# Two graph layers on one core: first batch over six PSUM banks, tail by output halves, attention of a period in four pieces

## The diff under test

The preparation of the first batch uses six banks, among them four of the attention's. Eight products into a bank come first on TensorE. `x` of batch 0 is loaded in whole tiles by two queues ahead of the weight. VectorE copies and scales the second half of the batch's tiles. In period 0 each probability transpose is issued one step later, and the blocks of the adjacency are transposed by a table: one block in period 0, and two in the last step of periods 1 to 4. The two attention halves in a period, three pieces each of 12, 6 and 14 and of 12, 14 and 6 column groups, become two pieces each, of 18 and 14 and of 16 and 16; period 0 keeps three. In the tail the columns of the last batch's adjacency are loaded so that each half of the product holds half of the output rows; the projection of batch 6 comes after the last attention, and its normalisation after that of batch 7's first layer.

```diff
+    turns = []
+    done = 0
+    for k in range(B * T):
+        j, i = k // T, k % T
+        n = 0 if k < T - 1 else 2 if 1 <= j <= 4 and i == T - 1 else 1
+        turns.append(range(done, done + n))
+        done += n
+    rest = range(done, B * T)
...
+    for b, item in (("e", ("xT", 0, 0)), ("u", ("xT", 0, 1)), ("h0", ("xp", 0, 0)), ("h1", ("xp", 0, 1)), ("h2", ("gram", 0, 0)),
+                    ("e", ("xpT", 0, 0)), ("u", ("xpT", 0, 1)), ("h0", ("y", 0, 0)), ("h1", ("y", 0, 1)),
+                    ("h2", ("xsT", 0, 0)), ("h3", ("xsT", 0, 1))):
...
+    for b, item in (("s0", ("w", B - 2, 0)), ("s1", ("w", B - 2, 1)), ("u", ("n", B - 1, 0)), ("e", ("n", B - 1, 1)),
+                    ("h0", ("w", B - 1, 0)), ("h1", ("w", B - 1, 1))):
...
             def load_quad(n):
                 j, c = n // Q, n % Q
+                if j == B - 1:
+                    for u in range(2):
+                        first = (c % 2 * 2 + u) * QN + c // 2 * P
+                        for q in (0, 2, 1, 3):
+                            sp.dma_start(adj_quad[q * S:(q + 1) * S, n % QUAD, u],
+                                         adj[j, first:first + P, q * QN:(q + 1) * QN]
+                                         .rearrange("(b r) k -> r b k", r=S)).then_inc(quad_in[n % QUAD], 16)
+                    return
...
-            load_x(sp, 0, 0)
+            load_x(sp, 0, (0, 2))
...
             def project(j, half):
-                taken(("n", j, 0))
-                taken(("n", j, 1))
+                taken(("n", j, half))
+                if j < B - 1:
+                    taken(("n", j, 1 - half))
+                if j == B - 2:
+                    pe.wait_ge(leaky_ready, B * T)
+                if j == B - 1:
+                    pe.wait_ge(h_taken, B * 2)
...
+            for n in range(8):
+                pe.matmul(bank["e"][:, 0:P], ident[:], ident[:], start=True, stop=True)
             for g in range(2):
                 prep_xT(0, g)
             pe.wait_ge(wa_in, 16)
             for g in range(2):
                 prep_xp(0, g)
+            prep_xpT(0, 0)
             prep_gram(0)
-            for g in range(2):
-                prep_xpT(0, g)
+            prep_xpT(0, 1)
...
                         if old:
-                            attend(j - 1, 1, 0, 12)
+                            attend(j - 1, 1, 0, 18)
...
                         if old:
-                            attend(j - 1, 1, 12, 18)
+                            attend(j - 1, 1, 18, C)
...
                     if i == 2:
-                        if old:
-                            attend(j - 1, 1, 18, C)
                         if nxt:
                             prep_xpT(j + 1, 0)
                             prep_xpT(j + 1, 1)
...
                     if i == 4:
                         if nxt:
                             prep_y(j + 1, 1)
-                        attend(j, 0, 0, 12)
+                        if old:
+                            attend(j, 0, 0, 16)
                         if last:
                             project(j - 2, 1)
                     if i == 5:
-                        attend(j, 0, 12, 26)
+                        if old:
+                            attend(j, 0, 16, C)
+                        else:
+                            attend(j, 0, 0, 12)
...
                     if i == 6:
                         if old:
                             aggregate(j - 1, 0, HT, T)
-                        attend(j, 0, 26, C)
+                        else:
+                            attend(j, 0, 12, 22)
...
-                    if i == 7 and old:
-                        aggregate(j - 1, 1, 0, T)
+                    if i == 7:
+                        if old:
+                            aggregate(j - 1, 1, 0, T)
+                        else:
+                            attend(j, 0, 22, C)
+            attend(B - 1, 1, 0, C)
             for half in range(2):
                 project(B - 2, half)
-            attend(B - 1, 1, 0, C)
...
+            load_x(act, 0, (1, 3))
             act.dma_start(wa_sb[:], w_a).then_inc(wa_in, 16)
-            load_x(act, 0, 1)
-            for g in range(2):
-                take_xT(0, g)
-            for g in range(2):
-                take_xp(0, g)
+            take_xT(0, 0)
+            take_xp(0, 0)
+            take_xpT(0, 0)
             take(("gram", 0, 0), gram[:])
-            for g in range(2):
-                take_xpT(0, g)
-            for g in range(2):
-                scale_xp(0, g)
+            scale_xp(0, 0)
...
+            take(("xT", 0, 1), xp_t[:, HT:T, :])
+            take(("xp", 0, 1), xp[:, HT:T, :])
+            take(("xpT", 0, 1), xp_t[:, HT:T, :])
             for g in range(2):
                 norm_squares(0, g)
             row_mask(0, 0)
+            dve.wait_ge(rmag_ready, 2)
+            for r in range(HT, T):
+                last = nc.vector.tensor_scalar(xp[:, r, :], xp[:, r, :], rmag[:, r:r + 1], None, ALU.mult)
+            last.then_inc(xs_second, 1)
...
+                    if j == 0 and i > 0:
+                        transpose_p(j, i - 1)
                     if i == 7:
                         finish_attention(j, 0)
-                    if j * T + i >= LAG:
-                        transpose_adj(j * T + i - LAG)
-                    transpose_p(j, i)
+                    for m in turns[j * T + i]:
+                        transpose_adj(m)
+                    if j > 0 or i == T - 1:
+                        transpose_p(j, i)
```

More of the change, by code:

```diff
@@ L30, in gnn_kernel @@
     QUAD = 2
-    LAG = 3
     def first_row(t):
         return (t % HT) * QN + (t // HT) * P
-    uses = {"e": [], "u": []}
-    for b, item in zip("eueueueueue", (("xT", 0, 0), ("xT", 0, 1), ("xp", 0, 0), ("xp", 0, 1), ("gram", 0, 0), ("xpT", 0, 0),
-                                       ("xpT", 0, 1), ("y", 0, 0), ("y", 0, 1), ("xsT", 0, 0), ("xsT", 0, 1))):
+    uses = {b: [] for b in ("e", "u", "h0", "h1", "h2", "h3", "s0", "s1")}
+    for b, item in (("e", ("xT", 0, 0)), ("u", ("xT", 0, 1)), ("h0", ("xp", 0, 0)), ("h1", ("xp", 0, 1)), ("h2", ("gram", 0, 0)),
+                    ("e", ("xpT", 0, 0)), ("u", ("xpT", 0, 1)), ("h0", ("y", 0, 0)), ("h1", ("y", 0, 1)),
+                    ("h2", ("xsT", 0, 0)), ("h3", ("xsT", 0, 1))):
         uses[b].append(item)
@@ L58, in gnn_kernel @@
             uses["u"].extend((("n", j - 1, 0), ("n", j - 1, 1)))
-    for b, item in zip("ueueue", (("w", B - 2, 0), ("w", B - 2, 1), ("n", B - 1, 0), ("n", B - 1, 1), ("w", B - 1, 0), ("w", B - 1, 1))):
+    for b, item in (("s0", ("w", B - 2, 0)), ("s1", ("w", B - 2, 1)), ("u", ("n", B - 1, 0)), ("e", ("n", B - 1, 1)),
+                    ("h0", ("w", B - 1, 0)), ("h1", ("w", B - 1, 1))):
         uses[b].append(item)
     place = {item: (b, n) for b in uses for n, item in enumerate(uses[b])}
+    turns = []
[6 more added lines that the diff above has]
+    rest = range(done, B * T)
     with ExitStack() as ctx:
@@ L113, in gnn_kernel @@
         h_ps = psum("h_ps", [P, Q, 512])
-        bank = {"e": psum("bank_e", [P, 512]), "u": psum("bank_u", [P, 512])}
+        bank = {"e": psum("bank_e", [P, 512])[:], "u": psum("bank_u", [P, 512])[:]}
+        for a in range(Q):
+            bank[f"h{a}"] = h_ps[:, a, :]
+        for a in range(2):
+            bank[f"s{a}"] = s_ps[:, a * 512:(a + 1) * 512]
         wa_in, w1_in, b0_in, b1_in = sem("wa_in"), sem("w1_in"), sem("b0_in"), sem("b1_in")
@@ L118, in gnn_kernel @@
         quad_in = [sem(f"quad_in{r}") for r in range(QUAD)]
-        x_in = [[sem(f"x_in{r}_{g}") for g in range(2)] for r in range(RING)]
+        x_in = [sem(f"x_in{r}") for r in range(RING)]
         rep_in = [sem(f"rep_in{g}") for g in range(Q - 1)]
@@ L143, in gnn_kernel @@
         out_ready = sem("out_ready")
-        rmag_ready, xs_ready = sem("rmag_ready"), sem("xs_ready")
+        rmag_ready, xs_ready, xs_second = sem("rmag_ready"), sem("xs_ready"), sem("xs_second")
         rtotal_ready = sem("rtotal_ready")
@@ L156, in columns, with quad_count, load_x @@
             return flat[:, j % 2].rearrange("p (q t i) -> p t q i", q=Q, t=T)[:, g * HT:(g + 1) * HT]
[L158 to L162, removed]
+        def quad_count(n):
+            return sum(Q * 16 if r < (B - 1) * Q else 2 * Q * 16 for r in range(n % QUAD, n + 1, QUAD))
+        def load_x(eng, j, groups):
+            for q in groups:
+                eng.dma_start(x_nat[q * S:(q + 1) * S, j % RING, :, 0:F], rows(x, j, q, 0, T)).then_inc(x_in[j % RING], 16)
         @block.sync
@@ L186, in store_out @@
                 for q in range(Q):
-                    sp.dma_start(rows(out, j, q, half * HT, (half + 1) * HT), z[q * S:(q + 1) * S, half * HT:(half + 1) * HT, :]).then_inc(out_done[half], 16)
-            load_x(sp, 0, 0)
+                    src = x1b if j == B - 1 else z
+                    sp.dma_start(rows(out, j, q, half * HT, (half + 1) * HT), src[q * S:(q + 1) * S, half * HT:(half + 1) * HT, :]
```

(77 more changed lines are left out.)

## The computation

```python
def _L0_gnn_ref(x, adj, W_a, bias):
    Xp = jnp.einsum('bnf,fo->bno', x, W_a)
    A = jnp.einsum('bno,bmo->bnm', Xp, Xp)
    mag = jnp.linalg.norm(A, axis=2, keepdims=True)
    A = A / (mag * jnp.swapaxes(mag, 1, 2))
    e = jnp.where(A >= 0, A, NEG_SLOPE * A)
    att = jnp.where(adj > 0, e, MASK_VAL)
    att = jax.nn.softmax(att, axis=2)
    h = jnp.einsum('bnm,bmf->bnf', att, x) + bias
    return jax.nn.elu(h)

def _L1_gnn_ref(x, adj, weight, bias):
    support = jnp.einsum('bni,io->bno', x, weight)
    out = jnp.einsum('bnm,bmo->bno', adj, support)
    return out + bias

x = _layernorm(x + _L0_gnn_ref(x, adj, L0_gnn_W_a, L0_gnn_bias), axis=-1)
x = _layernorm(x + _L1_gnn_ref(x, adj, L1_gnn_weight, L1_gnn_bias), axis=-1)
```

## Where the time went without the edit

| | before |
|---|---|
| time, median of 3 runs | 473.57 us |
| time of the profiled execution | 472.01 us |
| span of its trace | 470.2 us |
| TensorE (PE) busy | 423.0 us, 90% |
| VectorE (DVE) busy | 372.5 us, 79% |
| ScalarE (ACT) busy | 258.8 us, 55% |
| GpSimd (POOL) busy | 99.5 us, 21% |
| TensorE busy, 0 to 26 us | 13.8 us of 26 |
| TensorE busy, 26 to 68 us | 32.9 us of 42 |
| TensorE busy, 166 to 222 us | 54.8 us of 56 |
| VectorE busy, 166 to 222 us | 49.8 us of 56 |
| TensorE busy, 450 to 470.2 us | 9.0 us of 20.2 |

### Profiler output for the unedited kernel

How to read it: one execution, slowest core, us unless ns; L and a number is a source line. 1 busy time by engine, 2 the same in 40 slices (tenths; PEclk the granted TensorE clock), 3 DMA queues, 4 the chain that set the end, 5 groups by cost and what they waited for, 6 DMA issues and landing times.

```text
span 470.2 us, 13182 instructions
## 1 busy us (share of the span) xinstructions
PE 423.0 (90%) x5440; PEld 322.2 (69%) x5440; DVE 372.5 (79%) x848; ACT 258.8 (55%) x425; POOL 99.5 (21%) x161
## 2 busy tenths in 40 slices
PE   4587879999998999999998999999998999699981
PEld 3475769765977669765977679676977676675731
DVE  0248898987889978998889978998989979977803
ACT  2455665473664765566655666566755655354332
POOL 0100001140102501134102600134112610132242
PEclk9889989999999999999999999999999999799997
DMA  8992787989399959988499959978599749935011
GB/s 235 239 260 93 160 246 172 229 225 272 77 237 230 239 166 204 241 212 244 128 247 230 235 152 213 265 190 236 140 235 236 189 142 231 242 68 135 14 34 45
DMA packets 89212, 89.21 MB, mean 190 GB/s; under 512 B 6721, under 2 KB 80961, under 8 KB 89153
## 3 DMA queue, kind: packets, MB, share of 16 engines
q1 hardware_dynamic: 88432, 88.04, 75.7%
q10 hardware_dynamic: 720, 0.33, 0.2%
HBM read 84.15 MB, written 4.19 MB: 188 GB/s over the span
## 4 chain that ended last, share of the span: by engine, by line
PE 64%; DVE 21%; issue 6%; ACT 6%; POOL 1%; DMA 1%; ACTq 0%; DVEq 0%; POOLq 0%
PE h_ps L327 19%; PE bank_u L341 16%; PE s_ps L305 5%; PE s_ps L307 5%; PE s_ps L306 5%; DVE score L660 4%; DVE p_t L670 4%; PE bank_e L267 3%; ACT score L471 3%; PE bank_e L290 2%; PE bank_e L258 2%; DVE adj_t L682 2%; DVE square L693 2%; PE bank_e L354 2%; PE bank_u L354 1%
## 5 line engine op out<-in xcount | busy, mean ns | idle before, releaser
L660 DVE CUSTOM_DVE_ANT_0 score<-score,maskadd 128x1024 f32<-128x1024 f32 x64 | 78.2, 1221 | 47.9 <-ACT score L471 47.8
L475 ACT ACTIVATE score<-score,neg_max 128x1024 f32<-128x1024 f32 x64 | 73.6, 1150 | 74.9 <-DVE neg_max L660 74.9
L341 PE MATMUL bank_u<-adj_t,x 128*128 128x512 f32 x240 | 107.0, 593 | 1.6 <-ACT x L497 1.4
L471 ACT ACTIVATE score<-s_ps 128x1024 f32<-128x1024 f32 x64 | 65.4, 1022 | 66.0 <-PE s_ps L307 65.6
L327 PEld LDWEIGHTS h_ps<-x_rep,p_t 32*128 32x128 f32 x3072 | 91.0, 188 | 13.4 <-issue 12.6
L327 PE MATMUL h_ps<-x_rep,p_t 32*128 32x129 f32 x3072 | 98.2, 275 | 1.0 <-issue 1.0
L670 DVE STREAM_TRANSPOSE p_t<-score 128x1024 f32<-128x1024 f32 x64 | 77.6, 1212 | 4.3 <-ACT score L475 3.7
L341 PEld LDWEIGHTS bank_u<-adj_t,x 128*128 128x128 f32 x240 | 44.8, 190 | 50.6 <-issue 46.4
L682 DVE STREAM_TRANSPOSE adj_t<-adj_quad 128x1024 f32<-128x1024 f32 x64 | 78.8, 1233 | 0.2
L305 PE MATMUL s_ps<-xs_hi 128*128 128x512 f32 x128 | 60.7, 474 | 5.7 <-DVE xs_lo L701 4.5
L588 POOL TENSOR_SCALAR var_eps<-mv 128x4 f32<-128x4 f32 x32 | 10.2, 317 | 221.0 <-DVE mv L711 220.7
(11 more groups left out here) (68 smaller groups left out, 473.5 us busy)
## 6 DMA issues: line engine op xcount, KB each, us to landing
adj_nat<-in_adj_dram SPq DMA_DIRECT2D x64, 512.0 KB, 6.3
adj_quad<-in_adj_dram SPq DMA_DIRECT2D x128, 256.0 KB, 5.0
x_rep<-in_x_dram SPq DMA_DIRECT2D x96, 128.0 KB, 5.7
out_dram<-z SPq DMA_DIRECT2D x64, 64.0 KB, 1.8
x_nat<-in_x_dram SPq DMA_DIRECT2D x60, 64.0 KB, 4.1
x_nat<-in_x_dram ACTq DMA_DIRECT2D x4, 64.0 KB, 2.7
b_sb<-in_L_gnn_bias_dram SPq DMA_DIRECT2D x2, 64.0 KB, 7.5
wa_sb<-in_L_gnn_W_a_dram ACTq DMA_DIRECT2D x1, 64.0 KB, 2.5
```

Of the source, the lines that this page charges most:

```text
L341: mm = pe.matmul(dst[:], x1[:, m, :], adj_t[:, (j * 2 + half) % RING, m, :], start=(m == 0), stop=(m == T - 1))
L471: nc.scalar.activation(score[:, i % 2], s_ps[:], ACT.Prelu, alpha=SLOPE).then_inc(leaky_ready, 1)
L475: nc.scalar.activation(score[:, i % 2], score[:, i % 2], ACT.Exp, scale=-1.0, bias=neg_max[:, j % 2, i:i + 1]).then_inc(exp_ready, 1)
L660: nc.vector.tensor_tensor_reduce(score[:, i % 2], score[:, i % 2], maskadd[:, i % 2], -1.0, TOP, ALU.add, ALU.min, neg_max[:, j % 2, i:i + ...
```

## Forecast, written ahead of the run

TensorE was taken to set the pace, with VectorE's gapless 11.7 us from step 2's maximum fixing the next attention's start. 473.6 + 13 - 3.9 - 5 - 3 gave near 475; predicted 475.0 us, range 467.5 to 480.

## Measured

Change in run time: +1.8%.

The changed kernel takes 481.44 us (median of 4 runs, 480.82 to 486.14) and the kernel before 473.11 us (median of 4, 471.74 to 473.73). The ratio is 1.0185 with a 95% interval of 1.0148 to 1.0222: it is slower by 8.3 us. The span of the profiled execution goes from 470.2 to 480.3 us (its own time is 482.05 us).

A forecast was written before the change was run, and what follows sets the result against it.

The forecast's parts named there:

- The loss in the full periods: Periods 1 to 7: plus 2 us in each of five full periods, 2.5 in period 1, some 0.5 in the last, about plus 13.
- The rival: Periods: slack of VectorE and ScalarE takes up the moved piece, at most 0.5 us lost each, 464 to 466 us; faster 0.36.
- The first step that failed: Period 4: counted as one of five full periods, each plus 2 us from the moved 14-column piece.
- The second step that failed: First batch and period 0: minus 3.9 us from earlier first scores, and about minus 5 us in period 0.
- The head's term: First batch: six banks, shared copies and scaling, and x loaded first bring first scores from 24.1 to about 20.2, minus 3.9 us.
- Period 0: Period 0, paced by VectorE: four adjacency transposes (1.24 us each) leave and exponential waits of 1.2 us go, about minus 5 us.
- The tail: After the last period: attention starts 2.9 us earlier, 2.1 let through, and the last projection's 0.85 us wait goes: minus 3 us.

## Review

### Why the prediction was wrong in size and right in its mechanism

The prediction had 475.0 us, with a range of 467.5 to 480: 13 us lost in the periods and 11.9 us gained in the first batch, period 0 and the tail. Measured are 481.4 us, 1.4 above the range. The loss came for the reason given; what failed is the gains, of which about half came, and one period that lost 4.6 us more than forecast. That it came out slower was luck in part: with the gains as forecast, 12.1 us of loss and 11.9 of gain would have been a tie.

**The main cause.** The kernel is 8.3 us slower because the 14-column piece of the attention, 3.4 us of TensorE's work, was moved from behind the scores of a period's step 2 to ahead of them. With that one piece put back in its old place, and nothing else changed, the kernel took 466.7 us instead of 481.4. From these scores to the start of the next attention half it takes 14.45 us in a middle period of the kernel before, of the changed one, and of the kernel before with the four pieces alone. VectorE's in-order work sets that: its instructions from the maximum of step 2 to the end of the fourth transpose take 11.7 us and follow each other with no gap in the traces of these three kernels. When that chain was made 0.42 us shorter, by moving an addition ahead of the maximum, the distance fell by 0.42 us, to 14.03. Work ahead of these scores pushes the whole chain back; work behind them had been done in its shadow. The four pieces alone made the kernel before 12.1 us slower (472.2 to 484.2), and putting the six pieces back made the changed kernel 15.3 us faster (481.4 to 466.1). Since the kernel with the one piece put back still had four pieces of the same sizes, their number and size are not the cause.

**The loss in the full periods, forecast at 2 us each (3.4 us of slip, less 0.3 for each of two openings of pieces and 0.77 for a wait that goes): right.** With the four pieces alone, the time up to the scores of step 2 grew by 3.1 us, the rest shrank by 1.2, and each of five periods grew by 1.9. Period 1 was forecast at 2.5 and grew by 1.3 there and 2.0 in the changed kernel; period 7 at 0.5, and grew by 0.1.

**The rival, that slack in VectorE and ScalarE would take up the moved piece and leave 464 to 466 us: wrong.** TensorE's waits in periods 1 to 6 rose from 7.5 to 25.8 us. The largest of them, 2.55 us a period for a bank that VectorE had not read yet, looks like a cause of its own and is not one. With the addition that frees the bank moved ahead of the maximum that wait was gone, and the kernel gained 1.8 us instead of 12: TensorE waited 1.35 us for another bank and 1.42 us for the transpose in the same stretch.

**The first step that failed: period 4 as one of five equal periods.** The forecast gave it the +2 us of the others and put a pause that is no wait for data at nothing; it grew by 6.6. TensorE stands still there in the middle of an attention piece with its operands ready, and a VectorE instruction that takes 1.2 us elsewhere takes 2.59. Timeline of the changed kernel:

```profile
268.46 0.49 PE L363 MATMUL h_ps<-x_rep,p_t 32*128 32x129 f32 x3 [2.12 <-issue]
...
272.01 2.59 DVE L714 CUSTOM_DVE_ANT_0 score<-score,maskadd 128x1024 f32<-128x1024 f32 x1 [2.49 <-ACT score L523]
```

In the 2.3 us before this gap, packets of the queues that carry instructions run among the loads that fill the DMA engines (queue, kind: packets, MB, share of 16 engines):

```profile
q1 hardware_dynamic: 238, 0.52, 86.6%
q8 instruction: 1, 0.02, 3.1%
q14 instruction: 1, 0.01, 1.0%
```

The Trainium skill, page "Runtime: NRT & Kernel Launch", section "Instruction fetch mechanics", says that each engine's sequencer fetches its next block of code over a DMA queue of its own, and calls the cost mostly hidden. The trace fits the first part, and a gap of 2.12 us would not be hidden. In the three variants with such a pause in period 4 a packet of the same queue (q8, 0.02 MB) also starts within 1 us of the pause: at about 258.2, 267.5 and 273.4 us, with the pauses from 257.3, 267.4 and 273.3. But there are 43 of these packets in a run, most of them with no pause beside them; that the gap is a late block of code stays a guess, and no run isolated it. What the runs did show is when it comes. With the transposes of the adjacency back on the old schedule, and so the adjacency loads let go at other times, period 4 took 54.8 us; with the new schedule and the piece in its old place it still took 58.2; with the new schedule and all six pieces 54.5. So each such trace had the new schedule and the four pieces together; why they meet in a pause stays open.

**The second step that failed: head and period 0, forecast at -8.9 us together, measured at -4.3.** The head's term had the first scores at 20.2 us; they came at 22.6 (24.1 before). It took for granted that the weight would be there, and the weight was now issued behind `x` and beside the first adjacency rows: it landed 6.9 us after its issue (2.5 us before the change), and TensorE waited 2.20 us for it. So the first product with the weight started at 8.57 us, against 8.25 before the change. The granted clock then fell for what followed. These are windows of the changed kernel (us, TensorE busy, granted clock, DMA share, GB/s), the wait and the products behind it:

```profile
core 0: us, PE busy (x), PEclk, DMA share, GB/s
...
6.40:8.60 2.20, 0.03 (x1) 0.94 1.10 283
...
9.30:12.50 3.20, 3.20 (x20) 0.62 1.14 224
```

Before the change the same work had the full clock, and so it had in the kernel before with the four pieces alone (second line):

```profile
7.40:12.00 4.60, 3.89 (x20) 1.00 1.15 277
...
8.70:13.00 4.30, 4.26 (x20) 1.00 1.13 267
```

From 9.3 to 12.5 us the mean granted clock was 0.62, so most of it ran at the lower level (1.2 GHz), and the first products with the weight took 3.56 us for both halves, against 3.04 us (8.25 to 11.29) before the change; the clock is worth 0.5 us here. Even the 1.5 us gained is a lucky reading: in four more traces of kernels with this head and these loads the first scores start at 23.5 to 25.7 us, and in a second trace of a kernel with the old head at 25.8. Before the change TensorE also waited at this point, for `x`, and kept its clock: 1.42 us in the kernel before, 2.21 us with the four pieces alone. Loading the weight first did not mend it: the last quarter of `x` then landed at 12.1 us instead of 5.3, and the kernel took 490.3 us. The Trainium skill, page "DMA: Bandwidth & Descriptors", section "Issuing engines are not separate DMA queues", says that DMAs of all issuing engines run on the same 16 engines and interleave. The traces agree: that quarter, issued on ScalarE's queue together with the first adjacency rows on SyncE's, took 10.4 us to land, and the one issued just ahead of it 3.4 us. Period 0 gained 2.8 us where 5 were forecast. The forecast had let most of the four removed transposes of the adjacency (1.24 us each) through. With the four put back in period 0 by the old schedule, it took 37.1 us instead of 36.3: in one trace they are worth 0.8 us together, so that is the term that was too large. The steps took 4.1 to 5.0 us after the change, with ScalarE's copies and scaling between the exponential and the next slope; whether these hold them no run isolated.

**The tail, forecast at -3: measured at -3.8.** The attention of the last batch began right behind the last product instead of 2.9 us later, and all of that came through, not 2.1, because the projection of batch 6 moved into a stretch in which TensorE had idled for 1.44 us. No run took the tail's changes apart. From there to the last projection it ran without a gap.

**The sum.** The parts that the runs separate are +12.1 for the four pieces alone and -6.0 for the rest alone, +6.1 together; measured is +8.3. The 2 us between are near what period 4 takes only where both meet: it grew by 6.6 us in the changed kernel, by 1.9 with the four pieces alone and by 1.9 with the rest alone, where TensorE also pauses once for 1.4 us. The forecast had +13 and -11.9. In the two profiled executions the difference is 9.0 us more than forecast, and each of the two failed steps holds 4.6 us of that: the gains of head and period 0 that did not come, and the extra of period 4.

### What to carry to other kernels

Filler between two dependent stages isn't worth the same everywhere: find the event from which another in-order engine runs without a gap to the next thing that the busy engine needs, and keep filler behind that event, not ahead of it. A wait that appears inside such a stretch only shows where the idle time has come to lie; before mending it, compare the distance between the two ends of the stretch in both traces. At a kernel's start, count the operand that lands last: what was issued beside the first large load came 7 to 10 us later, in both orders tried. An order in which everything that the first products need goes out ahead of that load was not tried here; it is what these runs suggest.

### What the runs showed of the hardware that was not expected

Issue order in the first 1.6 us decided 6.8 us. A quarter of `x` (128 KB) issued on ScalarE's queue at about 1.6 us, with 1 MB of adjacency issued on SyncE's queue from 1.64 us, took 10.4 us to land; the quarter issued just ahead of it, at 1.16 us, took 3.4 us. In the changed kernel, where the second quarter was issued at about 1.2 us, it took 4.1 us, and there the 64 KB weight, issued at 1.67 us, took 6.9 us.

TensorE paused in the middle of an attention piece with nothing that it waited for in the records, for 2.1, 3.8, 2.7 and 2.8 us in period 4 of the changed kernel and of three of its variants (the piece put back, the addition moved, the weight loaded first), always ahead of the last three matmul records of a piece. In the kernel before, the longest such pause in any period is 1.0 us.

TensorE's granted clock fell to the lower level between 8 and 12 us in all six traces with the new head, where TensorE had worked from 1.5 us on and then waited 1.8 to 6.8 us. In the two traces with the old head, where it had idled until 4.8 and 5.4 us, it stayed at the full clock until 20 us at least, after waits of 1.42 and 2.21 us. So the length of the last wait alone does not tell it.
